# Hot-window adds moved behind the tail of each gather pass, and two more turns in the first tail loop

**Trace summary.** One profiled execution on the slowest core, in us unless ns is written; L12 is line 12 of the kernel. 1 busy time (PEld: TensorE's weight loads), 2 busy tenths in 40 slices (PEclk: granted clock), 3 DMA queues, 4 the chain that ended last, 5 costly groups with the idle time before them and its releaser, 6 DMA issues. The chain is left out here.

```text
span 15388.9 us, 172841 instructions
## 1 busy us (share of the span) xinstructions
PE 9965.8 (65%) x37130; PEld 6375.4 (41%) x37131; DVE 6792.6 (44%) x20397; ACT 1404.0 (9%) x4108; POOL 9707.6 (63%) x8863
## 2 busy tenths in 40 slices
PE   6777774444466666555545555588876888677775
PEld 4444444334335444334333333344443444334443
DVE  3333333333367775666656666333332333222223
ACT  1111111111100000000000000100000000000001
POOL 3888887777746666566655555366665666566662
PEclk7555556667787787667767677799997999889887
DMA  8888887777687775677747666477775777467773
GB/s 276 198 198 195 198 180 146 163 162 128 101 223 196 192 193 137 173 192 194 191 125 185 180 180 177 147 210 215 212 195 140 214 212 209 136 183 193 192 191 90
DMA packets 4070001, 2778.79 MB, mean 181 GB/s; under 512 B 430093, under 2 KB 3820298, under 8 KB 4069630
## 3 DMA queue, kind: packets, MB, share of 16 engines
q1 hardware_dynamic: 3529604, 2147.73, 50.7%
q0 software_dynamic: 508368, 612.97, 21.0%
q10 hardware_dynamic: 31722, 15.04, 0.3%
HBM read 2025.54 MB, written 778.19 MB: 182 GB/s over the span
## 5 line engine op out<-in xcount | busy, mean ns | idle before, releaser
L1012 POOL DMA_INDIRECT ring<-t_types,stage x3408 | 3273.1, 960 | 2164.6 <-issue 1349.2
L1012 POOL DMA_INDIRECT ring<-t_x,stage x2272 | 2213.4, 974 | 1450.6 <-issue 887.6
L1544 PE MATMUL bank<-work 128*128 128x512 f32 x5216 | 2624.0, 647 | 596.7 <-DMA work<-t_types 241.1
L1566 PE MATMUL bank<-ring 128*128 128x128 f32 x13632 | 2260.0, 320 | 974.6 <-DMA ring<-t_types,stage 236.2
L1566 PEld LDWEIGHTS bank<-ring 128*128 128x128 f32 x13632 | 2102.0, 229 | 1754.9 <-issue 1461.1
L2032 DVE TENSOR_REDUCE work<-work 128x512 f32<-128x2048 f32 x524 | 1911.5, 3648 | 1012.6 <-DMA work<-t_pairs 931.0
L968 POOL DMA_INDIRECT t_sums<-ring,stage x1136 | 1766.0, 1555 | 432.1 <-issue 262.4
L2007 DVE TENSOR_TENSOR acc<-acc,bank 128x128 f32 x1704 | 480.9, 282 | 3267.0 <-remote 2074.2
L1544 PEld LDWEIGHTS bank<-work 128*128 128x128 f32 x5216 | 1035.5, 210 | 1734.9 <-issue 1378.9
L1012 POOL DMA_INDIRECT ring<-t_h,stage x1136 | 1080.1, 951 | 782.3 <-ACT stage L1214 407.5
L1549 PE MATMUL bank<-work 128*128 128x512 f32 x1048 | 733.6, 788 | 454.8 <-issue 273.3
(11 more groups left out here) (298 smaller groups left out, 11271.9 us busy)
## 6 DMA issues: line engine op xcount, KB each, us to landing
work<-t_pairs SPq DMA_DIRECT2D x2352, 512.0 KB
t_pairs<-acc SPq DMA_DIRECT2D x272, 740.0 KB
t_pairs<-acc SPq DMA_DIRECT2D x272, 370.0 KB
t_pairs<-acc SPq DMA_DIRECT2D x74, 1360.0 KB
work<-t_types SPq DMA_DIRECT2D x294, 256.0 KB
t_types<-work SPq DMA_DIRECT2D x144, 512.0 KB
ring<-t_types,stage POOLq DMA_INDIRECT x3408
ring<-t_x,stage POOLq DMA_INDIRECT x2272
```

What stands on the lines that cost most here:

```text
L1012: pool.indirect_dma_start(msg[:, u, :], None, table, bass.IndirectOffsetOnAxis(ap=stage[:, u:u + 1], axis=0)).then_inc(slot_dma[u], 16)
L1544: mm = pe.matmul(bank[4 + half][:, :], dense_t[:, tile, k_ * D:(k_ + 1) * D] if ph > 3 else dense_x[:, tile, :], dense_b[:, half, k_ * 4:( ...
L1566: mm = pe.matmul(bank[q][:, 0:P], msg[:, u, :], hot[:, u, :], start=k_ == 0, stop=k_ == K - 1)
```

**Old kernel.**

- median of 3 executions: 15376.67 us (15361.56 to 15390.61)
- profiled execution: 15390.61 us, span 15388.9 us
- mean granted clock of TensorE: 0.764
- TensorE matmul busy: 9965.8 us (65%)
- GpSimd busy: 9707.6 us (63%)
- VectorE busy: 6792.6 us (44%), 20397 instructions
- ScalarE busy: 1404.0 us (9%)
- `acc` adds of the turns (L2007): 1704 instructions, 480.9 us busy
- hot-window adds (L2072): 48 instructions, 6079.4 to 15111.4 us

**Computes.**

```python
msg = concat([x[row], edge_attr], axis=1) @ W1 + b1      # L1: one pass
agg = segment_sum(msg, col, num_segments=x.shape[0])

w = edge_weight / maximum(deg, 1e-12)[dst]               # L2: two passes
agg = segment_sum(w[:, None] * x[src], dst, num_segments=x.shape[0])
agg = agg / maximum(deg, 1.0)[:, None]
return agg @ Wl.T + x @ Wr.T

for _ in range(3):                                       # L3: three passes
    t = einsum('nd,kod->kno', h, W_et) + b_et[:, None, :]
    a = segment_sum(t[etypes, src], dst, num_segments=n_nodes)
    h = gru_cell(a, h, W_ih, b_ih, W_hh, b_hh)
```

**Modification.** In each pass VectorE's wait for the last dense product and the eight hot-window adds move from between turn SURE - 1 and the tail to behind the tail, just ahead of the wait for `added` and its last increment. MID grows from SURE + 2 (71) to SURE + 4 (73), so that every `tail` loop of every engine runs over four turns instead of two; turns 71 and 72 find the test false and take the Else branch, where there is one.

```diff
 PS = NQ * TURNS
-MID = SURE + 2
+MID = SURE + 4
 ADDS = PS + 2
@@ gather_steps (VectorE)
                 pairs_of_turns(v, body)
                 turn(SURE - 1)
-                v.wait_ge(dense_done, ph * UNITS)
-                v.wait_ge(added, (SURE - 1) * NQ + ((ph - 1) * ADDS + 1))
-                for i, g in enumerate(WINDOWS):
-                    node = loaded(v.engine, hot_row[0:1, g:g + 1], 1, HOT - P, "the kernel bounds a hot group's first node")[0]
-                    into = acc[:, bass.ds(node, P)]
-                    link(v.tensor_tensor(into, into, bank[4 + i // 4][:, i % 4 * P:(i % 4 + 1) * P], ALU.add))
 
                 def last_sums(t):
                     off = nodes(t - 1)
@@
                 tail(v, used, turn, no_turn)
                 with v.If(used - (TURNS - 1) > 0):
                     last_sums(TURNS)
+                v.wait_ge(dense_done, ph * UNITS)
                 v.wait_ge(added, ph * ADDS - 1)
+                for i, g in enumerate(WINDOWS):
+                    node = loaded(v.engine, hot_row[0:1, g:g + 1], 1, HOT - P, "the kernel bounds a hot group's first node")[0]
+                    into = acc[:, bass.ds(node, P)]
+                    link(v.tensor_tensor(into, into, bank[4 + i // 4][:, i % 4 * P:(i % 4 + 1) * P], ALU.add))
                 v.sem_inc(added, 1)
                 v.wait_ge(added, ph * ADDS)
```

**After the run.** Slower: a run takes 0.52% more time than it did.

The changed kernel takes 15470.18 us (median of 5 executions, 15437.32 to 15477.78), the kernel before 15379.75 us (median of 5, 15361.56 to 15408.27). The ratio is 1.0052, with a 95% interval of 1.0036 to 1.0067: slower by 90 us, where 38 us were forecast, and outside the stated range of 15392 to 15436 us.

A forecast was written before the change was run, and what follows sets the result against it. The prediction took gathers and TensorE to set the pace before the tail, and everything to wait for VectorE at each pass end. It summed 15376.7 + 36 (adds) + 2 (longer tail loop) = 15415 us, range 15392 to 15436 us.

The forecast's parts named there:

- its direction: Whole kernel: the change makes it slower, chance 0.65, against 0.30 for the same and 0.05 for faster.
- The place of the eight window adds was free before: Before the tail: gathers and TensorE set the pace, VectorE idles 3.82 to 4.36 us behind the adds; removing them gains nothing.
- the prediction's own counter: Turn 69: adds held up one-hot matrices, delaying TensorE and gathers by most of 6 us a pass; time stays near 15378 us.
- At the new place they are exposed in full, 36 us: End of each pass: eight adds at 0.755 us delay everything after them, 6.0 us a pass, 36 us over six.
- The longer tail loop costs 0.3 us a pass, 2 us in all: Tail loop on VectorE: two added empty turns, one taking over the last sums, cost 0.3 us a pass, 2 us in all.

**Why the prediction was wrong: its direction held, one term was mis-sized.**

**The place of the eight window adds was free before: right.** The prediction read the 3.82 and 4.36 us of idle time behind the adds as slack. With the adds left out altogether the kernel took 1.0006 (0.9997 to 1.0015) times the time of the kernel before: nothing is to be had there, and the prediction's own counter, that the adds held up the next turn, is refuted.

**At the new place they are exposed in full, 36 us: right, and a little too low.** With only the move (MID unchanged) the kernel took 15437.89 us, 37 us above the 15401.13 us of the control, a build of the kernel before that differs in two range checks alone and was measured beside it, and the stretch from the last add of a turn to the release grew from 0.5 to 7.05 us, 6.5 us a pass and 38.8 us over six. The forecast was eight adds at 0.755 us, 6.0 us a pass. Of the half microsecond that is missing in it, 0.4 us is one longer step: from the fifth window add to the sixth it took 1.13 to 1.16 us in passes 2 to 6, not 0.755. Why, no run shows. The last 0.1 us lies ahead of the first add and behind the last one.

**The longer tail loop costs 0.3 us a pass, 2 us in all: wrong, and this is the failed step.** With only MID raised to SURE + 4 and the adds in their old place the kernel took 15424.35 us, 23 us above the control, and the release (VectorE's increment that lets the steps start) came 4.9 us behind the last add instead of 0.5, 28.6 us over six passes in place of the 2 us. The 0.3 us had no row behind it. The prediction counted the instructions of an empty turn and did not ask where they and the jump behind them fall. These inputs use 71 turns. With MID = 71 the loop ended, the branch over the second loop was taken, and only then came the last four sums, so the jump was hidden by the wait for TensorE. With MID = 73 turn 71's skip, still in the loop, takes the last sums, and behind them come the empty turn 72 (1.0 us, and 1.07 us each for two more of them with MID raised to SURE + 6), the jump (2.7 us with no instruction behind it), and the tests and counts of the skip. The jump was in the kernel before, and visible: the first add behind it has 3.07 us of idle time that no other engine ended, in the timeline row

```profile
6124.63 0.29 DVE L2007 TENSOR_TENSOR acc<-acc,bank 128x128 f32 x1 [3.07 <-issue]
```

in a stretch where the next add to `acc` waits 5.48 us for TensorE's products. An idle time put down to "issue" that is hidden today is a price that a reordering can bring out.

**The main cause of the measured loss is the longer way from the last sum to the release at the end of each of the six passes.** It grew from 3.6 to 72.0 us in the profiled executions, 68 us of the 90, and from 3.6 to 71.2 us when the whole change was measured again against the control, where the medians differ by 65 us. Of a pass's 11 us, 6.5 are the eight adds and their register loads, and 4.4 are control flow of VectorE alone: an empty turn, the jump, the skip behind it. Little absorbs it: the next pass gathers what the steps store, and the steps took 670.8 us against 672.5 in the first pair of profiles and 665.1 against 670.5 in the second, 2 to 5 us less.

**What is not settled is the rest of the 90 us.** With 38.8 us for the adds and 28.6 us for the tail in place of 36 and 2, the prediction's sum would be 15444 us, still 26 us under the measured median. The first comparison's interval reaches down to a ratio of 1.0036, 55 us, and the second measurement of the whole change gave 1.0045 (1.0028 to 1.0061). The 142 us by which the turns were longer in the profiled execution of the changed kernel did not come again: in the second measurement they were 10 us longer than the control's. Kernels with the same turns differed by as much as that on another chip, so the execution may have run on such a one. A small loss inside the turns is not excluded, but no run shows one that stands above their scatter from pass to pass.

The Trainium skill, "Runtime: NRT & Kernel Launch", section "Instruction fetch mechanics", says that instructions are prefetched in sequence and that a taken branch to a target outside the pages at hand makes the engine wait for the fetch of that page. The traces agree on the wait and on the fetch: in all eight kernels measured, VectorE's jump at the end of the first tail loop (L504) is followed by 2.7 to 3.8 us without an instruction, while the loop's branch back to its head leaves some 0.14 us (in the kernel with MID alone). With MID raised, one packet of the queue that the profile calls "instruction" stands in each of these 24 stretches, and the next instruction comes 1.74 to 2.04 us behind its start; where the packet started later (1.87 us behind the jump instead of 0.94), the gap was 3.76 us instead of 2.68. No run moved the target nearer, so how the gap hangs on the distance is not shown.

**What to carry to other kernels.**

Before work is moved behind a loop or a loop's bound is changed, walk through the control flow at the values that the inputs give, and mark what comes behind the last instruction on which others wait: branches and empty turns count there like work. Put such jumps and the skipping of unused iterations ahead of a wait that hides them, and small adds where their engine already waits for another one. A change that is repeated at every stage end is best checked by the time from the last needed result to the release, which here showed half a microsecond where the total time scattered by 50.

**What the runs showed of the hardware.**

- The jump over the unused part of the tail left VectorE's sequencer 2.7 to 3.8 us without an instruction; the branch back to the head of the short loop about 0.14 us. The same test at L504 left TensorE's sequencer 0.06 us in each of the six passes (in the kernel with MID alone), so not every engine pays there; where its code goes on was not looked into.
- The length of such a gap follows the packet of the queue q14 ("instruction", 8 KB): 0.93 to 1.87 us from the jump to its start, and 1.74 to 2.04 us from there to the next instruction (24 jumps, MID raised).
- The branch over the unused last sums left 0.15 us from the second pass on, but in the first pass 0.49 us in the control and 1.70 to 1.75 us with MID raised. With MID raised a packet of q14 starts 1.76 to 1.77 us ahead of the next instruction; in the control there is none. What the 0.49 us are is open.
- An empty turn, with the loop's branch, two tests inside it and two semaphore increments (three in the first pass), is 1.0 us of VectorE's sequencer (1.09 us in the first pass).
- Eight adds, each with its node register loaded just ahead of it, came every 0.755 us for 0.29 us of work; behind the tail one of the seven steps took 1.13 to 1.16 us in passes 2 to 6.
- Asserting the range of a loaded register where it is loaded cost nothing that can be measured: ratio 1.0001 (0.999 to 1.0011).
- The same kernel was 0.8% slower on one chip than on another (15528.24 and 15406.95 us); kernels profiled on the two had steps of the same length (667 to 670 and 665 to 671 us) and longer turns on the slower one (10454 to 10471 against 10316 to 10333 us).
